# The triangular inverse of a delta-rule stage: block transposes on VectorE, 64x64 images through DRAM, an earlier substitution

## The edit

The substitution of the next pair (`small_start`, `small_rows`) is called ahead of convolution taps, and the last products of the next pair's `LT` ahead of the state's update. The blocks go through DRAM as whole 64x64 images: two transfers out and four in, four out and two in, instead of eight and one, one and eight. The inverse is turned by VectorE's transpose, which turns each 32x32 block in its place; TensorE's turns and ScalarE's copies are gone. At level 32 only the left 32 columns are turned, joined and masked, and only the right 32 columns get a delta.

```diff
@@ -973,7 +973,7 @@
 
 LEVELS = [16, 32]
 BLK = 16
-NBLK = P // BLK
+PER = D // BLK
 SMALL_STEPS = 2 * (BLK - 1) + 1
 NG = 4
 WPAIR = KC * 4 * P + 3 * TAPS
@@ -1192,6 +1192,8 @@
         TT = sb("TT", [P, NG, B, D])
         TN = sb("TN", [P, NG, B, D])
         joined = sb("joined", [P, NG, B, D])
+        TN_left = sb("TN_left", [P, NG, B, D // 2])
+        joined_left = sb("joined_left", [P, NG, B, D])
         rows_of = sb("rows_of", [P, NG, B, D])
 
         u = sb("u", [P, NG, B, D])
...
@@ -1290,39 +1294,43 @@
                 def send_blocks(n, par):
 
                     if n > 0:
-                        sp.wait_ge(small_L_loaded, n * 16)
+                        sp.wait_ge(small_L_loaded, n * PER * 16)
                     sp.wait_ge(LT_done, (n + 1) * NG * B)
-                    for blk in range(NBLK):
-                        rows = slice(blk * BLK, (blk + 1) * BLK)
-                        sp.dma_start(blocks_L[blk].rearrange("x j i -> j x i"),
-                                     LT[rows, par, :, :, rows].rearrange("p q b t -> p (q b) t"))\
-                            .then_inc(blocks_out, 16)
-                    sp.wait_ge(blocks_out, (n + 1) * NBLK * 16)
+                    for h, half in enumerate(HALVES):
+                        sp.dma_start(image_L[h].rearrange("x j i -> j x i"),
+                                     LT[half, par, :, :, half].rearrange("p q b t -> p (q b) t"))\
+                            .then_inc(image_L_out, 16)
+                    sp.wait_ge(image_L_out, (n + 1) * 2 * 16)
                     if n > 0:
                         sp.wait_ge(small_done, n * SMALL_STEPS)
-                    sp.dma_start(small_L[:, :, :], blocks_L.rearrange("k x j i -> (k x) j i"))\
-                        .then_inc(small_L_loaded, 16)
+                    for blk in range(PER):
+                        rows, part = slice(blk * BLK, (blk + 1) * BLK), slice(32 * blk, 32 * (blk + 1))
+                        sp.dma_start(small_L[part, :, :], image_L[:, :, rows, rows].rearrange("h x j i -> (h x) j i"))\
+                            .then_inc(small_L_loaded, 16)
 
                 def fetch_blocks(n):
 
                     sp.wait_ge(small_done, (n + 1) * SMALL_STEPS)
                     if n > 0:
-                        sp.wait_ge(TB_loaded, n * NBLK * 16)
+                        sp.wait_ge(TB_loaded, n * 2 * 16)
+                    for blk in range(PER):
+                        rows, part = slice(blk * BLK, (blk + 1) * BLK), slice(32 * blk, 32 * (blk + 1))
+                        sp.dma_start(image_T[:, :, rows, rows].rearrange("h x j i -> (h x) j i"), small_T[part, :, :])\
+                            .then_inc(small_T_out, 16)
+                    sp.wait_ge(small_T_out, (n + 1) * PER * 16)
+                    if n > 0:
                         sp.wait_ge(TT_done, ((n - 1) * NL + 1) * NG)
-                    sp.dma_start(blocks_T.rearrange("k x j i -> (k x) j i"), small_T[:, :, :])\
-                        .then_inc(small_T_out, 16)
-                    sp.wait_ge(small_T_out, (n + 1) * 16)
-                    for blk in range(NBLK):
-                        rows = slice(blk * BLK, (blk + 1) * BLK)
-                        c0 = blk * BLK % D
-                        sp.dma_start(TB[rows, :, :, c0:c0 + BLK].rearrange("p q b t -> p (q b) t"),
-                                     blocks_T[blk].rearrange("x j i -> j x i")).then_inc(TB_loaded, 16)
-
+                    for h, half in enumerate(HALVES):
+                        sp.dma_start(TB[half, :, :, :].rearrange("p q b t -> p (q b) t"),
+                                     image_T[h].rearrange("x j i -> j x i")).then_inc(TB_loaded, 16)
+
+                sp.dma_start(image_T.rearrange("h x j i -> (h x j i)").rearrange("(p n) -> p n", p=P),
+                             I_["zeros"][:, 0:2 * NG * B * D * D // P]).then_inc(image_zero, 16)
                 load_pair(0, 0)
                 load_pair(1, 1)
                 sp.dma_start(w_out[:, :].unsqueeze(1), wo_src(0)).then_inc(wo_loaded, 16)
                 send_blocks(0, 0)
-                sp.wait_ge(blocks_zero, 1)
+                sp.wait_ge(image_zero, 16)
                 fetch_blocks(0)
                 for p in range(NP):
                     n = p + 1
@@ -1412,43 +1420,32 @@
                                              rows, start=True, stop=True)
                     last.then_inc(kk_in_psum, 1)
 
-                def turn(p, lv, q):
-
-                    if lv == 0:
-                        pe.wait_ge(TB_loaded, (p + 1) * NBLK * 16)
-                        if p > 0:
-                            pe.wait_ge(o_tok_done, (p - 1) * NG + q + 1)
-                    else:
-                        pe.wait_ge(TT_done, (p * NL + lv - 1) * NG + q + 1)
-                    inv = TB if lv == 0 else TT
+                def join(p, par, lv, q):
+
+                    if lv == 0 and p > 0:
+                        pe.wait_ge(o_tok_done, (p - 1) * NG + q + 1)
+                    pe.wait_ge(TN_done, (p * NL + lv) * NG + q + 1)
+                    out, turned = (C, TN) if lv == 0 else (C_half, TN_left)
                     for b in range(B):
                         for half in HALVES:
-                            last = pe.matmul(C[q][half, b, :], inv[half, q, b, :], ident2[half, :],
+                            last = pe.matmul(out[q][half, b, :], LT[half, par, q, b, half], turned[half, q, b, :],
                                              start=True, stop=True)
-                    last.then_inc(TN_in_psum, 1)
-
-                def join(p, par, lv, q):
-
-                    pe.wait_ge(TN_done, (p * NL + lv) * NG + q + 1)
+                    last.then_inc(join_in_psum, 1)
+
+                def delta(p, lv, q):
+
+                    pe.wait_ge(joined_done, (p * NL + lv) * NG + q + 1)
                     for b in range(B):
                         for half in HALVES:
-                            last = pe.matmul(C[q][half, b, :], LT[half, par, q, b, half], TN[half, q, b, :],
-                                             start=True, stop=True)
-                    last.then_inc(join_in_psum, 1)
-
-                def delta(p, lv, q):
-
-                    pe.wait_ge(joined_done, (p * NL + lv) * NG + q + 1)
-                    inv = TB if lv == 0 else TT
-                    for b in range(B):
-                        for half in HALVES:
-                            last = pe.matmul(C[q][half, b, :], joined[half, q, b, :], inv[half, q, b, :],
-                                             start=True, stop=True)
+                            if lv == 0:
+                                last = pe.matmul(C[q][half, b, :], joined[half, q, b, :], TB[half, q, b, :],
+                                                 start=True, stop=True)
+                            else:
+                                last = pe.matmul(C_half[q][half, b, :], joined_left[half, q, b, :],
+                                                 TT[half, q, b, RIGHT], start=True, stop=True)
                     last.then_inc(delta_in_psum, 1)
 
                 def invert(n, par, after_n, behind):
-                    for q in range(NG):
-                        turn(n, 0, q)
                     for q in range(NG):
                         join(n, par, 0, q)
                         if after_n:
@@ -1457,8 +1454,6 @@
                         delta(n, 0, q)
                     if after_n:
                         to_tokens(n + 1, 1 - par, 4)
-                    for q in range(NG):
-                        turn(n, 1, q)
                     if after_n:
                         to_tokens(n + 1, 1 - par, 5)
                     for q in range(NG):
@@ -1551,10 +1546,10 @@
                     for hd in range(2):
                         solve_last(p, hd)
                     next_products(2)
+                    next_products(3)
                     update_state(p, par)
                     for hd in range(2):
                         out_rows(p, par, hd)
-                    next_products(3)
                     read_state(p, par)
                     run_ahead(0, 1)
                     for hd in range(2):
@@ -1666,18 +1661,10 @@
                         act.wait_ge(AT_done, p * 2 * NG)
                     nc.scalar.activation(decay[:, q], four(q), ACT.Exp).then_inc(decay_done, 1)
 
-                def copy_turned(n, lv, q):
-                    act.wait_ge(TN_in_psum, (n * NL + lv) * NG + q + 1)
-                    nc.scalar.copy(TN[:, q], C[q]).then_inc(TN_done, 1)
-
                 def invert(n, after_n, behind):
-                    for q in range(NG):
-                        copy_turned(n, 0, q)
                     if after_n:
                         for m in range(4):
                             square_of(n + 1, m)
-                    for q in range(NG):
-                        copy_turned(n, 1, q)
                     if behind:
                         copy_oT(n - 1)
 
...
@@ -1849,17 +1836,36 @@
```

(70 more changed lines are left out.)

## What the kernel has to compute

```python
q, k = _l2norm(q) * DK ** -0.5, _l2norm(k)          # after a causal 4-tap convolution
g = -exp(A_log) * softplus(a + dt_bias); beta = sigmoid(b)
def step(S, (q_t, k_t, v_t, g_t, b_t)):               # 256 steps, per batch row and head
    S = S * exp(g_t)
    delta = (v_t - k_t @ S) * b_t
    S = S + outer(k_t, delta)
    return S, q_t @ S
o = o * rsqrt(mean(o * o) + EPS) * norm_weight * sigmoid(z)
return o.reshape(B, S, NH * DV) @ w_out.T             # B 4, S 256, NH 32, DK = DV = 64
```

## The kernel as it stood

| | before |
|---|---|
| time, median of 3 runs | 1669.64 us (1669.49 to 1670.65) |
| the profiled execution's own time / its span | 1662.67 us / 1660.7 us |
| TensorE products, weight loads | 1315.0 us (79%), 953.2 us (57%) |
| VectorE | 998.8 us (60%) |
| ScalarE, GpSimd | 476.0 us (29%), 400.3 us (24%) |
| one pair in the middle (from one `seen` to the same one of the next pair, 959.72 to 1029.22) | 69.5 us |
| idle TensorE ahead of the level 16 turns, all pairs | 123.5 us, ended by the load of `TB` |

### Its profile

One profiled execution on the slowest core, in us unless ns is written; L12 is line 12 of the kernel. 1 busy time (PEld: TensorE's weight loads), 2 busy tenths in 40 slices (PEclk: granted clock), 3 DMA queues, 4 the chain that ended last, 5 costly groups with the idle time before them and its releaser, 6 DMA issues. The chain is left out here.

```text
span 1660.7 us, 31792 instructions
## 1 busy us (share of the span) xinstructions
PE 1315.0 (79%) x12724; PEld 953.2 (57%) x12724; DVE 998.8 (60%) x2529; ACT 476.0 (29%) x1041; POOL 400.3 (24%) x350
## 2 busy tenths in 40 slices
PE   2888858856879897888978889788897987885685
PEld 1555544533657566576665666656666665674452
DVE  2888851245775767757677576775767767643222
ACT  0444431222332322323223232332323323112120
POOL 1000003034124122241322413224132241211304
PEclk9999978977899899998999899998998999985798
DMA  5000023610100100001010010100101001002272
GB/s 171 1 1 1 1 80 120 192 54 29 27 14 18 30 8 24 13 19 30 8 24 12 19 30 8 24 11 20 30 8 24 9 23 17 8 11 59 93 220 89
DMA packets 105260, 65.56 MB, mean 39 GB/s; under 512 B 75493, under 2 KB 92924, under 8 KB 105056
## 3 DMA queue, kind: packets, MB, share of 16 engines
q1 hardware_dynamic: 102048, 55.49, 12.7%
q0 software_dynamic: 3072, 8.11, 1.6%
HBM read 50.22 MB, written 17.83 MB: 41 GB/s over the span
## 5 line engine op out<-in xcount | busy, mean ns | idle before, releaser
L1352 PE MATMUL psum<-d_xT,d_w_pair 128*128 128x512 f32 x384 | 183.8, 618 | 4.8 <-DMA d_w_pair<-in_d_w_pair 4.7
L1762 DVE SCALAR_TENSOR_TENSOR d_conv_qk<-d_pad,d_w_pair,d_conv_qk 128x1024 f32<-128x1024 f32 x96 | 121.7, 1282 | 71.3 <-ACT d_conv_qk L1660 70.1
L1426 PE MATMUL psum<-d_ident,d_TB 64*64 64x64 f32 x1024 | 57.3, 307 | 123.5 <-DMA d_TB<-small_blocks 123.5
L2037 POOL TENSOR_TENSOR d_o_sum_e<-d_o_sum,d_q_floor 128x16 f32<-128x16 f32 x16 | 17.1, 1066 | 488.4 <-DVE d_o_sum L1831 488.4
L1426 PEld LDWEIGHTS psum<-d_ident,d_TB 64*64 64x64 f32 x1024 | 54.6, 218 | 126.5 <-DMA d_TB<-small_blocks 126.5
L1808 DVE SCALAR_TENSOR_TENSOR d_LT<-psum,d_k_weight,d_decay 128x128 f32<-128x128 f32 x256 | 72.0, 344 | 80.1 <-PE psum L1411 79.5
L2032 POOL TENSOR_TENSOR d_decay_incl<-d_decay,tri_incl 128x512 f32<-128x512 f32 x64 | 79.0, 1263 | 166.6 <-ACT d_decay L1667 166.6
L1352 PEld LDWEIGHTS psum<-d_xT,d_w_pair 128*128 128x128 f32 x384 | 69.6, 193 | 76.2 <-issue 67.0
L1636 ACT COPY d_pad<-psum 128x512 f32<-128x512 f32 x96 | 56.4, 587 | 194.5 <-PE psum L1352 194.5
L1854 DVE TENSOR_TENSOR d_joined<-psum,d_off_mask 128x256 f32<-128x256 f32 x128 | 54.2, 424 | 95.7 <-PE psum L1435 94.1
L1671 ACT COPY d_TN<-psum 128x256 f32<-128x256 f32 x128 | 47.7, 372 | 178.9 <-PE psum L1426 174.2
(11 more groups left out here) (211 smaller groups left out, 2827.2 us busy)
## 6 DMA issues: line engine op xcount, KB each, us to landing
m_w_gu<-in_m_w_gu SPq DMA_DIRECT2D x32, 352.0 KB, 5.2
d_w_pair<-in_d_w_pair SPq DMA_DIRECT2D x16, 518.0 KB, 3.6
m_w_d<-in_m_w_d SPq DMA_DIRECT2D x32, 176.0 KB
m_rows<-slot_rows SPq DMA_DIRECT2D x32, 128.0 KB, 3.0
slot_results<-m_res SPq DMA_DIRECT2D x32, 128.0 KB, 5.5
d_w_out<-in_d_w_out SPq DMA_DIRECT2D x16, 128.0 KB, 2.2
small_blocks<-d_LT SPq DMA_DIRECT2D x128, 16.0 KB, 1.7
d_small_L<-small_blocks SPq DMA_DIRECT2D x16, 128.0 KB, 2.0
```

The source lines that it names most:

```text
L1352: last = pe.matmul(PS[:, m % 4, :], w_pair[:, par, w0:w0 + P], xT[:, c, half * 512:(half + 1) * 512], start=(c == 0), stop=(c == KC - 1))
L1426: last = pe.matmul(C[q][half, b, :], inv[half, q, b, :], ident2[half, :], start=True, stop=True)
L1762: nc.vector.scalar_tensor_tensor(out=conv_of(par, j), in0=pad[:, j, :, tap:tap + T], scalar=w_pair[:, par, w0:w0 + 1], in1=conv_of(par, j) ...
```

## Forecast, written ahead of the run

TensorE's wait for the inverted blocks and the turn were the target, with VectorE busy throughout that wait; 1.0 + 0.6 + 0.3 - 0.5 = 1.4 us a pair, 21 us over 15 pairs, gave 1649 us, between 1627 and 1674.

## Measured

Slower: a run takes 4.2% more time than it did.

The kernel after takes 1738.72 us (median; 1734.46 to 1743.88), the kernel before on the same chip 1669.57 us. The ratio is 1.0423, with a 95% interval of 1.0384 to 1.0461: slower by 4.2%. The span of the profiled execution is 1738.7 us, and the mean granted clock of TensorE fell from 0.911 to 0.837. A pair in the middle takes 75.03 us (from one first join to the next, 955.04 to 1030.07) instead of 69.5.

The account below looks back on a forecast made before the run.

Parts of the forecast that it names:

- level 32: At level 32, half the columns and no turn gain TensorE some 0.6 us, behind VectorE's work grown by eight transposes.
- the 8 us wait for the blocks: TensorE waits 7.97 us for the inverted 16x16 blocks, then turns them at low clock, 3.68 us against 2.08 later.
- Level 16: First join follows VectorE's taps and one transpose, at 987.2 instead of about 989.7; some 1.0 us left at first delta.
- the products moved ahead: Products called earlier in the pair give some 0.3 us.
- lost to the blocks: The blocks' longer way to the substitution ends at 964 to 966.5, VectorE's first tap being at 964.80: 0.5 us taken off.
- 1.6 us go back: TensorE still starts its joins at low clock, so about 1.6 us of the 2.5 us gained is lost again.
- The way through DRAM: Blocks travel to the substitution in two legs of 2048 pieces, 8 to 10.5 us, from an LT ready about 2 us sooner.
- The way to a slower kernel: Legs take 12 us or more, VectorE and TensorE's carry stall, each pair loses 1 us: about 1685 us; slower overall 0.20.
- The sum: Per pair 1.0 + 0.6 + 0.3 - 0.5 = 1.4 us saved; over 15 pairs, 21 us.

## Afterwards

### Why the prediction was wrong, and where it was right

The main cause of the slower kernel is TensorE's clock, not the work. At level 32 the change spares TensorE its turn, so that TensorE reaches the transposes of the previous pair's output before VectorE has made `v_tok`, the scaled values of the next pair; it waits, as the transposes write the PSUM banks out of which `v_tok` is made. The wait grew from 0.75 to 2.35 us, the granted clock fell behind it from 1.00 to 0.51, and it stayed there through the rest of the inverse and most of the decays, the products that start the next pair's matrices. From the first delta of level 16 (TensorE's product with the inverse) to the decays it took 21.70 us instead of 16.99, and the decays themselves took 5.14 us instead of 3.67. With that wait filled by idle products of TensorE the changed kernel took 1655.21 us, 0.9919 of the kernel before.

**The step that failed: level 32.** The prediction said that TensorE gains 0.6 us a pair there because its turn goes and its products have half the columns. Instead 4.7 us were lost up to the decays (21.70 - 16.99) and 1.5 us in them. The term that was missing is the clock: the prediction had counted a low clock behind the 8 us wait for the blocks, but for the wait at level 32, which the change makes longer, it counted none. It put the gain "behind VectorE's work", yet did not ask what becomes of time spared on TensorE when VectorE is little sooner: `v_tok` starts 6.6 us behind the first delta, against 7.2 us before, so most of the 2.08 us of the turn became a wait. (Of the eight transposes that the prediction added to VectorE's work there, four stand ahead of the first join.) And half the columns spare nothing: the join of four groups took 2.08 us with 64 columns and 2.06 us with 32. With the wait filled, the way from the first delta to the decays took 16.64 us (993.58 to 1010.22), so with the clock up level 32 gains 0.35 us, not 0.6.

**What keeps the clock low.** The fall and its length have been separated. With the wait as it is and the delta behind it at 64 columns instead of 32, the clock still fell in every pair but came back within two projections, and the kernel took 1.0131 of the time before instead of 1.0423. So some 2.9 points hang on the narrow delta; some 2.1 more hang on the wait and the fall behind it (1.0131 to 0.9919), and both go when the wait is filled. Each ratio is against the kernel before on the same chip; a kernel with the wait filled and 64 columns was not run, so the shares hold in this order. With a wait of 2.48 us put into the kernel before, by idle sums on VectorE, the clock fell in 7 of 14 pairs. Why it fell in all pairs of the changed kernel is not settled; TensorE had been at full clock for 7.5 us ahead of the wait there, for about 12 us in the kernel before. The Trainium skill, in "TensorE: Matmul & The Clock Gate", section "HAM oscillation — how this bites in real kernels", describes a loop whose waits make every round start on the low clock again. The trace of the changed kernel agrees: the clock fell behind this wait in all 14 pairs, and in 13 it stayed low through all four projections of the output.

**Level 16: mechanism right, worth little in all.** The prediction said that the first join follows VectorE's taps, whenever the blocks come, and gains 2.5 us there, with 0.3 us more from the products moved ahead and 0.5 us lost to the blocks, 2.3 us in all. With the wait filled, the part from the decays to the first join took 45.33 us (941.94 to 987.27) instead of 47.55 (942.16 to 989.71), 2.2 us less. It said that 1.6 us go back because TensorE starts at its low clock; from the first join to the first delta the changed kernel took 6.53 us instead of 4.96. These terms promised 0.8 us a pair, 12 us, for this part alone. Yet with it alone (TensorE's turn and 64 columns put back at level 32) the kernel took 1669.2 us, ratio 1.0006 (0.9988 to 1.0024). In its trace a pair took 69.1 us on average over 13 pairs (first projections at 530.51 and 1428.81), before 69.6 (517.20 and 1422.07): a gain of 0.5 us, some 6.5 us in 13 pairs. And the first pair, which the prediction left out, lost most of that: its inverse has no other work beside it to cover the ways through DRAM, TensorE waited 15.05 us ahead of its first join where it waited 7.54 us ahead of its turns before, and from its decays to those of the second pair it took 57.0 us (411.10 to 468.12) instead of 51.9 (402.66 to 454.55).

**The way through DRAM: right.** The prediction gave the two legs of the blocks, out to DRAM and in again to VectorE, 8 to 10.5 us; they took 8.6. VectorE's wait ahead of the substitution was 4.15 us in place of 3.94 us ahead of its first tap before. The way to a slower kernel that the prediction named, legs of 12 us and VectorE stalled, is not what made it slow.

**The sum.** The prediction said 1.4 us less a pair and 1649 us. With the wait filled and so the clock held up, a pair took 68.28 us, 1.2 us less, and the kernel 1655.21 us. So apart from level 32 the terms were about right for a TensorE whose speed does not depend on its waits; the pair of the changed kernel as it stands lies 6.75 us above that (75.03 - 68.28).

### What to carry to other kernels

When a change takes work from TensorE, look for the next operand that another engine sets: if that does not come sooner, the work spared becomes a wait, and a wait ahead of a long run of products can cost more in clock than its own length: here it grew by 1.6 us, and the pair lay 6.75 us above the one with the wait filled. Check the granted clock by stretches and the durations of products that the change does not touch, before looking for a slower transfer or a stall. Work left in the gap (1655.21 us) or wider products behind it (1693.9 us) made the faster kernel here, against 1738.72 us. To have the operand earlier would take the wait away itself; that was not tried.

### What the runs showed of the hardware

- The granted clock fell in every one of 14 pairs behind a wait of 2.35 us, in 7 of 14 behind one of 2.48 us in the kernel before with idle sums put in, and in none behind one of 1.07 us there.
- A busy TensorE did not always have its clock back: from 969.0 to 983.2 of the kernel after it was busy 13.64 of 14.20 us at 0.51, with 32-column deltas between the projections; it rose in the decays. With 64 columns in the same delta the clock was 0.51 from 949.6 to 956.0 and 1.00 from 957.0 on.
- Products of 64x64 weights with 32 columns took as long as with 64: 2.06 and 2.08 us for four groups. The Trainium skill, in "TensorE: Matmul & The Clock Gate", section "Wait — 56ns, not 53.3ns?", says that the distance of two products never drops below about 25 ns however few the columns, and gives 13.3 ns of array time for 32. The trace agrees that the time stops falling with the columns: it has 32 ns for each of the 64 instructions in both cases, above the 25 ns of the Trainium skill.
- VectorE's transpose of 32x32 blocks took 1.42 us for four tiles of 128x256, 0.36 us each.
